# Pairwise dot products of two samples in one 54x54 matmul, in four parts per tile, with a store per tile

## The diff under test

- A dots matmul takes the 54 columns of two samples on both sides, in one half (64 columns) of the array; the two 27x27 blocks on its diagonal are the products, the other two blocks are not used. There are 64 such matmuls per tile instead of 128 of 27x27.
- A tile's dots go in four parts of 16 matmuls in place of two halves of 64, alternating between the two PSUM banks. Parts 0 and 2 are copied out by ScalarE, 1 and 3 by VectorE; each copy still moves 128x432 numbers, the unused blocks with them. A lookup stands between parts 1 and 2 in most tiles.
- The buffer of products holds one tile with 54 columns, and is stored tile by tile: four stores per tile of half the bytes each, in place of four per unit. The loads of ids are put at other places between them. The pairs still come back once per unit.
- Turns and lookups are dealt out anew between the dots; ScalarE takes the high part of a table one step sooner; the split of the first layer's weights comes after the second tile's dots in place of the first's; VectorE splits the pairs after its part 1 copy, and in the last unit before the dots. Columns of the dense vectors are laid out by tile.

```diff
-QUADRANT = 32
-SAMPLES_PER_GROUP = P // QUADRANT
+PAIRED = 2
+SIDES = 2
+SIDE = P // SIDES
+BOTH = PAIRED * VECTORS
+SAMPLES_PER_GROUP = SIDES * PAIRED
 GROUPS = P // SAMPLES_PER_GROUP
-UNIT_GROUPS = TILES_PER_UNIT * GROUPS
-HALVES = 2
-HALF_GROUPS = GROUPS // HALVES
+DOTS_PARTS = 4
+PART_GROUPS = GROUPS // DOTS_PARTS
+DOTS_BANKS = 2
+PARTS_PER_BANK = DOTS_PARTS // DOTS_BANKS
...
+def tile_dots(u, j, amid=None):
+    for part in range(DOTS_PARTS):
+        if part == DOTS_BANKS and amid is not None:
+            yield amid
+        yield "dots", u, j, part
...
-        for g in range(BANKFULS - 1):
-            yield "look up", u + 1, g
-            yield "turn", u, j, g
-        yield "turn", u, j, BANKFULS - 1
-        yield "look up", u + 1, BANKFULS - 1
-        yield "dots", u, j, 0
-        yield "look up", u + 1, BANKFULS
-        yield "dots", u, j, 1
+        for k, turns in enumerate(((0,), (1,), (2,), (3, 4), ())):
+            yield "look up", u + 1, k
+            for g in turns:
+                yield "turn", u, j, g
+        yield from tile_dots(u, j, ("look up", u + 1, 5))
...
-    products_store = products.rearrange("(n m) (s g) -> n m s g", m=VECTORS, g=UNIT_GROUPS)
-    products_store_tile = products.rearrange(
+    products_store = products.rearrange(
...
-        prods = sb("prods", [P, VECTORS, UNIT_GROUPS])
-        dense_t = sb("dense_t", [P, 2, SAMPLES_PER_GROUP, TILES_PER_UNIT, GROUPS])
+        prods = sb("prods", [P, BOTH, GROUPS])
+        dense_t = sb("dense_t", [P, 2, TILES_PER_UNIT, P])
...
-        dots = [pb(f"dots{b}", [P, HALF_GROUPS, QUADRANT]) for b in range(HALVES)]
+        dots = [pb(f"dots{b}", [P, PART_GROUPS, SIDE]) for b in range(DOTS_BANKS)]
...
+        def store_products(engine, j, s, stored):
+            first = s // PAIRED * SIDE + s % PAIRED * VECTORS
+            mine = s % PAIRED * VECTORS
             engine.dma_start(
-                products_store_tile[:, :, j, s, :], prods[quadrant(s), :, j * GROUPS : (j + 1) * GROUPS]
+                products_store[:, :, j, s, :], prods[first : first + VECTORS, mine : mine + VECTORS, :]
             ).then_inc(stored, 16)
+        def tile_out(engine, t):
+            for b in range(DOTS_BANKS):
+                engine.wait_ge(dots_read[b], (t + 1) * PARTS_PER_BANK)
...
-            def move_unit(u):
-                for b in range(HALVES):
-                    sp.wait_ge(dots_read[b], (u + 1) * TILES_PER_UNIT)
+            def store_tile(u, j):
+                tile_out(sp, u * TILES_PER_UNIT + j)
                 if u >= 1:
                     sp.wait_ge(pairs_landed, u * LOADS)
-                if u + 2 < UNITS:
-                    load_ids((u + 2) * ID_GROUPS + 1)
                 for s in range(SAMPLES_PER_GROUP):
-                    sp.dma_start(products_store[:, :, s, :], prods[quadrant(s), :, :]).then_inc(prods_stored, 16)
-                sp.wait_ge(prods_stored, (u + 1) * STORES)
+                    store_products(sp, j, s, prods_stored)
+            def load_unit(u):
+                sp.wait_ge(prods_stored, (u + 1) * TILES_PER_UNIT * STORES)
...
+                store_tile(u, 0)
                 load_dense(u + 1)
                 if u + 2 < UNITS:
                     load_ids((u + 2) * ID_GROUPS)
-                move_unit(u)
-            for b in range(HALVES):
-                sp.wait_ge(dots_done[b], LAST * TILES_PER_UNIT)
+                    load_ids((u + 2) * ID_GROUPS + 1)
+                store_tile(u, 1)
+                load_unit(u)
...
+        def part_out(part):
+            src = dots[part % DOTS_BANKS][:, :, :BOTH].rearrange("p g m -> p m g")
+            return prods[:, :, part * PART_GROUPS : (part + 1) * PART_GROUPS], src
+        def parts_done(u, j, part):
+            return (u * TILES_PER_UNIT + j) * PARTS_PER_BANK + part // DOTS_BANKS + 1
...
+            def dots_out(u, j, part):
+                act.wait_ge(prods_stored, (u * TILES_PER_UNIT + j) * STORES)
+                act.wait_ge(dots_done[0], parts_done(u, j, part))
+                nc.scalar.copy(*part_out(part)).then_inc(dots_read[0], 1)
...
+            split_table(1)
             for kind, *x in prologue_steps():
                 if kind == "look up":
                     u, k = x
-                    if k + 1 < ONE_HOT_TABLES:
-                        split_table(k + 1)
+                    if k + 2 < ONE_HOT_TABLES:
+                        split_table(k + 2)
...
-                            if x[2] == 0:
-                                if 1 <= u < LAST and j == 0:
-                                    split_pairs(u - 1)
-                                dots_out(u, j)
-                                if u == 0 and j == 0:
-                                    split_w1()
-                            elif (u, j) == (LAST, 1):
-                                last_tile_out(act)
+                            if x[2] == 0 and 1 <= u < LAST and j == 0:
+                                split_pairs(u - 1)
+                            if x[2] % DOTS_BANKS == 0:
+                                dots_out(*x)
+                            elif x == [0, 1, DOTS_PARTS - 1]:
+                                split_w1()
...
-            def dots_out(u, j):
-                if u >= 1 and j == 0:
-                    dve.wait_ge(prods_stored, u * STORES)
-                dve.wait_ge(dots_done[1], u * TILES_PER_UNIT + j + 1)
-                nc.vector.tensor_copy(*half_out(u, j, 1)).then_inc(dots_read[1], 1)
-            for b in range(HALVES):
+            def dots_out(u, j, part):
+                dve.wait_ge(prods_stored, (u * TILES_PER_UNIT + j) * STORES)
+                dve.wait_ge(dots_done[1], parts_done(u, j, part))
+                nc.vector.tensor_copy(*part_out(part)).then_inc(dots_read[1], 1)
...
+                        elif kind == "dots":
+                            if x == [LAST, 0, 0]:
+                                split_pairs(u - 1)
+                            if x[2] % DOTS_BANKS == 1:
+                                if tuple(x) in NEXT_LOOKUP:
+                                    one_hots(*NEXT_LOOKUP[tuple(x)])
+                                dots_out(*x)
+                            if x[2] == 1 and 1 <= u < LAST and j == 0:
+                                split_pairs(u - 1)
+                            if x == [0, 1, DOTS_PARTS - 1]:
                                 split_w1()
-                            if (u, j) in AFTER_DOTS:
-                                one_hots(*AFTER_DOTS[u, j])
-                            if u >= 1 and j == 0:
-                                split_pairs(u - 1)
-                            dots_out(u, j)
...
-            def dot_products(u, j, half):
-                q, t = u % 2, u * TILES_PER_UNIT + j
-                if half == 0:
+            def dot_products(u, j, part):
+                q, t, bank = u % 2, u * TILES_PER_UNIT + j, part % DOTS_BANKS
+                if part == 0:
                     turns = (t + 1) * BANKFULS
                     for b in range(2):
                         pe.wait_ge(turned_read[b], (turns + 1 - b) // 2)
                     if j == 0:
                         pe.wait_ge(acc_read, read_for[u])
                         if u == 0:
-                            pe.wait_ge(dots_blank, HALVES)
-                if t >= 1:
-                    pe.wait_ge(dots_read[half], t)
-                for x in range(HALF_GROUPS):
-                    for s in range(SAMPLES_PER_GROUP):
-                        at = ((half * HALF_GROUPS + x) * SAMPLES_PER_GROUP + s) * VECTORS
-                        vectors = E[:, q, j, at : at + VECTORS]
+                            pe.wait_ge(dots_blank, DOTS_BANKS)
+                if parts_done(u, j, part) >= 2:
+                    pe.wait_ge(dots_read[bank], parts_done(u, j, part) - 1)
+                for x in range(PART_GROUPS):
+                    for side in range(SIDES):
+                        at = ((part * PART_GROUPS + x) * SAMPLES_PER_GROUP + side * PAIRED) * VECTORS
+                        vectors = E[:, q, j, at : at + BOTH]
                         last = nc.tensor.matmul(
-                            dots[half][s * QUADRANT : s * QUADRANT + VECTORS, x, :VECTORS], vectors, vectors,
+                            dots[bank][side * SIDE : side * SIDE + BOTH, x, :BOTH], vectors, vectors,
                             start=True, stop=True,
                         )
-                last.then_inc(dots_done[half], 1)
+                last.then_inc(dots_done[bank], 1)
```

More of the change, by code:

```diff
@@ L103, in top1_row_order @@
     return list(range(DIM)) + list(range(DIM + PAIRS, 2 * DIM + PAIRS)) + pairs
+def tile_dots(u, j, amid=None):
[3 more added lines that the diff above has]
+        yield "dots", u, j, part
 def prologue_steps():
-    turns = {0: (0, 0), 2: (0, 1), 3: (0, 2), 4: (0, 3), 5: (0, 4), 7: (1, 0)}
+    turns = {1: (0, 0), 3: (0, 1), 4: (0, 2), 6: (0, 3), 7: (0, 4), 8: (1, 0)}
     for k in range(ONE_HOT_TABLES):
```

(131 more changed lines are left out.)

3 lines of the change are left out of this document (removed).

## The computation

```python
e = jnp.stack([tbl_f[ids[:, f]] for f in range(26)], axis=1)     # (2048, 26, 128)
combined = jnp.concatenate([dense[:, None, :], e], axis=1)       # (2048, 27, 128)
interactions = jnp.einsum('bnd,bmd->bnm', combined, combined)
z = jnp.concatenate([dense, interactions[:, triu_i, triu_j]], axis=1)
h = jnp.concatenate([z, dense], axis=1)                          # (2048, 607)
h = jnp.maximum(h @ W_top1 + b_top1, 0.0)                        # 512
h = jnp.maximum(h @ W_top2 + b_top2, 0.0)                        # 256
y = h @ W_top3
```

## The kernel as it stood

| what | before |
|---|---|
| median of 3 runs | 396.06 us |
| profiled execution, its own time | 395.26 us |
| its span in the trace | 393.5 us |
| mean granted TensorE clock | 0.965 of full speed |
| TensorE matmul (PE) busy | 339.9 us, 86% |
| TensorE weight load (PEld) busy | 316.2 us, 80% |
| VectorE (DVE) busy | 223.4 us, 57% |
| ScalarE (ACT) busy | 171.7 us, 44% |
| GpSimd (POOL) busy | 265.7 us, 68% |
| DMA packets | 47324, 31881 of them under 512 B |

### Its profile

How to read it: one execution, slowest core, us unless ns; L and a number is a source line. 1 busy time by engine, 2 the same in 40 slices (tenths; PEclk the granted TensorE clock), 3 DMA queues, 4 the chain that set the end, 5 groups by cost and what they waited for, 6 DMA issues and landing times.

```text
span 393.5 us, 14380 instructions
## 1 busy us (share of the span) xinstructions
PE 339.9 (86%) x6232; PEld 316.2 (80%) x6232; DVE 223.4 (57%) x664; ACT 171.7 (44%) x339; POOL 265.7 (68%) x282
## 2 busy tenths in 40 slices
PE   0686899998899989897999989998999999239597
PEld 0675679897889889796989989998989898238596
DVE  3798979998437864293738783596439560000000
ACT  2554444254442645263443545263527353323522
POOL 6777777777777777777777777777777777730010
PEclk9988999999999999999899999999999999859989
DMA  7998533364324533264324642363326422541230
GB/s 203 258 242 239 166 89 112 94 171 131 104 55 117 146 108 97 53 170 134 108 51 128 174 104 63 100 157 109 97 59 172 132 64 54 131 143 19 42 53 7
DMA packets 47324, 45.80 MB, mean 116 GB/s; under 512 B 31881, under 2 KB 37728, under 8 KB 47262
## 3 DMA queue, kind: packets, MB, share of 16 engines
q1 hardware_dynamic: 37612, 26.80, 25.3%
q0 software_dynamic: 8800, 17.95, 17.6%
q10 hardware_dynamic: 850, 0.15, 0.2%
HBM read 38.88 MB, written 5.98 MB: 114 GB/s over the span
## 4 chain that ended last, share of the span: by engine, by line
PE 70%; DMA 9%; issue 6%; DVE 5%; POOL 4%; SPq 3%; ACT 2%; DVEq 0%; ACTq 0%
PE acc L793 16%; PE acc L794 14%; PE dots L827 12%; PE acc L853 8%; PE acc L869 7%; PE turned L807 6%; POOL rows L454 4%; DVE one_hot L718 4%; PE acc L845 3%; DMA ids_spread<-one_hot_ids_in 3%; DMA products_scratch<-prods 3%; DMA rows<-table_in,ids_all 2%; SPq L513 2%; PE acc L903 2%; PE acc L881 2%
## 5 line engine op out<-in xcount | busy, mean ns | idle before, releaser
L454 POOL DMA_INDIRECT rows<-table_in,ids_all x272 | 263.2, 968 | 84.1 <-issue 77.4
L718 DVE TENSOR_SCALAR one_hot<-ids_spread,row_number 125x256 fp32r<-125x256 int32 x624 | 194.4, 386 | 80.2 <-PE acc L794 55.9
L793 PE MATMUL acc<-one_hot,table_hi 125*128 125x256 f32 x624 | 163.3, 300 | 17.6 <-DVE one_hot L718 16.6
L794 PE MATMUL acc<-one_hot,table_lo 125*128 125x256 f32 x624 | 154.9, 285 | 0.0
L793 PEld LDWEIGHTS acc<-one_hot,table_hi 125*128 125x128 f32 x624 | 121.2, 194 | 22.4 <-issue 11.4
L794 PEld LDWEIGHTS acc<-one_hot,table_lo 125*128 125x128 f32 x624 | 121.8, 195 | 0.3 <-issue 0.3
L607 ACT COPY E<-acc 128x128 f32<-128x128 f32 x144 | 46.3, 433 | 99.5 <-PE acc L794 99.5
L621 ACT COPY E<-turned 128x512 f32<-128x512 f32 (+1 forms) x80 | 82.7, 1058 | 4.2 <-PE turned L807 4.2
L827 PE MATMUL dots<-E 128*27 128x27 f32 x4096 | 55.0, 193 | 16.1 <-issue 10.5
L827 PEld LDWEIGHTS dots<-E 128*27 128x27 f32 x4096 | 45.1, 104 | 28.0 <-issue 21.0
L807 PE MATMUL turned<-identity,rows 128*128 128x128 f32 x288 | 44.4, 276 | 4.7 <-DMA rows<-table_in,ids_all 3.3
(11 more groups left out here) (40 smaller groups left out, 152.2 us busy)
## 6 DMA issues: line engine op xcount, KB each, us to landing
ids_spread<-one_hot_ids_in SPq DMA_DIRECT2D x24, 384.0 KB, 4.0
products_scratch<-prods SPq DMA_DIRECT2D x28, 182.2 KB
rows<-table_in,ids_all POOLq DMA_INDIRECT x272
E<-table_in SPq DMA_DIRECT2D x5, 448.0 KB
pairs_t<-products_scratch SPq DMA_DIRECT2D x14, 117.0 KB
late_stages<-table_in SPq DMA_DIRECT2D x2, 560.0 KB
rows<-dense_in SPq DMA_DIRECT2D x8, 128.0 KB, 2.4
pairs_t<-products_scratch SPq DMA_DIRECT2D x7, 104.0 KB
```

Of the source, the lines that this page charges most:

```text
L454: pool.indirect_dma_start(out=rows[:, j, n, :], out_offset=None, in_=tables[f], in_offset=bass.IndirectOffsetOnAxis(ap=ids_all[:, col : co ...
L718: nc.vector.tensor_scalar(one_hot[:r, i % ONE_HOT_RING, :], ids_spread[:r, n % ID_BUFFERS, k % PER_ID_GROUP, :], row_number[:r, kind, c : ...
L793: nc.tensor.matmul(bank[:, :UNIT], table_hi[:r, c0 + c, :], hot, start=(c == 0), stop=False)
L794: nc.tensor.matmul(bank[:, :UNIT], table_lo[:r, c0 + c, :], hot, start=False, stop=(c == chunks_of[k] - 1)).then_inc(one_hot_used, 1)
```

## Timing with the edit

The kernel now needs 4.1% less time.

The changed kernel takes 376.09 us (median of 4 runs, 375.82 to 378.38) against 395.07 us before (median of 4): ratio 0.959, 95% interval 0.954 to 0.963. Run again beside the later experiments it took 377.29 us against 392.94 us, ratio 0.962, interval 0.957 to 0.967. The time before also spreads more between runs (388.9 to 398.0 us over those sessions). Some executions of one kernel are over 1% slower than its others; medians and ranges here are of all runs, ratios of the fast ones alone.

A forecast was written before the change was run, and what follows sets the result against it. TensorE was taken to bound the kernel where the change acts: 14 to 24 us off the dots, 6 us back in stops, so 8 to 18 us off, 13 in the middle, giving 383 us, range 369 to 403.

The forecast's parts named there:

- A tile goes from 4.4 us to 2.9 to 3.5 us, which gives 14 to 24 us.: Dots on TensorE: 128 instructions per tile at 23 to 27 ns save 0.9 to 1.5 us per tile over 16 tiles.
- the 23 to 27 ns forecast: Dots on TensorE: expected time per 54-column instruction, with two halves of the array at work at once.
- 1.82 us, 14 ns per instruction, for an undisturbed half before: Dots before the change: a half of 128 instructions, taken as undisturbed, to show that parts of the array overlap.
- Fewer instructions should also shorten the gaps: Dots on TensorE: halving 4096 instructions to 2048 should shorten gaps put down to issue; no separate size given.
- The weight loads stay hidden and parts of the array overlap.: Dots on TensorE: condition for 23 to 27 ns per instruction, with weight loads of twice the columns hidden.
- The feared other side: Dots: weight loads do not overlap streaming or halves alternate; 35 to 45 ns per instruction, kernel 402 to 420 us; slower: 0.22.
- The store takes as long for half the bytes, so the pairs come no sooner and TensorE stops for 6 us in all.: Units' first tiles: 5.65 us store issue unchanged; part 2 waits for part 0's bank, about 1 us in six units.
- The 6 us of stops: First tiles of six units: TensorE stops about 1 us each while ScalarE's copy of part 0 is late.
- The further copies are free.: VectorE and ScalarE: 32 further copies of 0.5 to 0.6 us fall into idle time.
- 19 were put down in the middle: Dots on TensorE: middle of the forecast gain of 14 to 24 us over 16 tiles.

## Looking back

### Why the forecast of 383 us came out about right, with its terms wrong

**The main cause.** The change gained 19 us of span (393.5 to 374.3 us), 11.0 us of it in the dots, because TensorE hardly stops inside the dots any more. The array does not do the products faster. In the kernel before, the weight loads of the dots stood idle for 28.0 us, 21.0 us of it at "issue", where nothing that the profile shows was waited for; in the changed kernel it is 6.6 us and 2.7 us. Two parts of the change do this. Two samples in one 54x54 matmul, with 64 such matmuls per tile, are about half of the gain: with the 27x27 form put back into the changed kernel it took 384.8 us, ratio 0.980 (0.970 to 0.991) to the kernel before, against 0.959 and 0.962 with the paired form, so the form is about 2%, some 8 us. Stores per tile are most of the other half: put alone into the kernel before, they brought it to 387.1 us, ratio 0.986 (0.979 to 0.993), about 1.4%, 5.8 us, and 5.0 us of that is seen in the dots' matmuls (71.1 to 66.1 us with their idle time). The new order of turns and lookups with the earlier high parts was worth nothing alone (ratio 0.998, 0.993 to 1.003). The ratios of the pieces have intervals of 0.5 to 1% to each side, so the split between them is no finer than that.

**"A tile goes from 4.4 us to 2.9 to 3.5 us, which gives 14 to 24 us."** The rate was right and the size was not. A 54-column instruction takes 27.2 ns (1.74 us for 64), the slow end of the 23 to 27 ns forecast. The dots' matmuls with their idle time fell from 71.1 to 60.5 us, 10.6 us, of which 5.0 us are also there with quadrants and stores per tile alone. The mis-sized step was to set a bare rate after against an account before: the 4.4 us per tile held all busy and idle time, and by the same account a tile costs 3.8 us after (60.5 us over 16), not 3.5.

The forecast also took 1.82 us, 14 ns per instruction, for an undisturbed half before. It was not: its weight loads stop twice, for some 0.2 and 0.3 us. The one half without a stop took 1.20 us, 9.4 ns per instruction, against 1.74 us for the same products in the paired form. So the array itself is slower with the paired form; what it takes away is the stops, which made halves of up to 3.81 us before and 1.74 us every time after. "Fewer instructions should also shorten the gaps" stood in the forecast as an extra; it is the whole effect of the form.

**What the stops are.** Take the time from the start of one weight load of the dots to the next. In the kernel before, 69 of these steps are over 80 ns, and all the others are 8.7 ns on average. Ten of them are over 0.4 us, 12.5 us in all, and 59 are shorter, 15.0 us in all. With stores per tile alone the long ones are 7 with 6.0 us, and the short ones stay (63 with 15.9 us). In the paired form no step is over 80 ns, but for two of 0.14 us in its second profile.

The long stops fit the arrival of instructions. Over the five kernels with 27-column matmuls there are 38 of them, and 36 ended 1.2 to 1.6 us after a packet of the instruction queue had landed. For one, in the second tile of unit 2, the packet was under way from 159.07 to 160.30 us, the last weight load before the stop began at 160.21 us, and the next came here:

```profile
161.72 0.20 PEld L827 LDWEIGHTS dots<-E 128*27 128x27 f32 x16 [1.41 <-issue]
```

The Trainium skill, page "Runtime: NRT & Kernel Launch", section "Instruction fetch mechanics", says that instructions come in blocks of 16 KiB, 256 instructions, by a DMA queue of the sequencer's own, and that the cost of crossing into the next is mostly hidden. The first half agrees with the trace: TensorE's matmuls and weight loads, 12464 before and 8368 after, would fill 48.7 and 32.7 such blocks, and the instruction queue moved 49 and 33 packets of 16 KB. The second half does not for this stage: in the half without a stop, 128 matmuls with as many weight loads use up such a block in 1.20 us, while the six stops over 1 us in the kernel before ended 2.2 to 2.7 us after their packet had started, and gaps of up to 2.2 us are seen.

No run changed the supply of instructions alone, so that this is the cause rests on the times of the packets and on what halving the instructions did. What the short stops are stays open. So does why stores per tile halve the long ones with the same matmuls. Less congestion of the DMA engines was a candidate, but the stop just shown (1.31 us from matmul to matmul) stands in a stretch where their share was only 0.19.

A long stop can cost more than itself. After one of 1.5 us (183.7 to 185.2 us) the mean granted clock was 0.91 from 186.2 to 204.3 us, and TensorE took 18.1 us for what took 16.2 us a unit later at 1.00. Not each long stop had this: after one of 1.6 us at 227.1 us the clock stayed at 1.00. From 109.1 to 310.2 us the changed kernel ran at 1.00 throughout.

**"The weight loads stay hidden and parts of the array overlap."** Right. In the changed kernel two halves of the array together take an instruction in 27.2 ns, while one instruction's 54 columns alone would take 46 ns at the rate of the turns (an estimate from 0.11 us for 128). The Trainium skill, page "TensorEngine Tiling (Array Packing)", section "Key Properties", says that different tiles can load weights and multiply in parallel; the trace agrees. The same page of the Trainium skill, section "Instruction Overhead", says that a matmul of one column has the same latency as one of 60. If all parts of the array are at work at once, one of the four quadrants takes 37.6 ns for an instruction of 27 columns (4 times 9.4) and one of the two halves 54.4 ns for one of 54 (2 times 27.2), both estimates; by that the latency is not the same here, and no run has a single matmul of this kind by itself. The feared other side, halves that take turns at 35 to 45 ns, did not come; its sum, by its own terms, is 404 to 423 us rather than 402 to 420.

**"The store takes as long for half the bytes, so the pairs come no sooner and TensorE stops for 6 us in all."** Wrong in both parts. The issue of four stores fell from 5.65 to 3.70 us, and from first store to first load of pairs it went from 9.06 to 6.34 us, though the number of rows in a store stayed the same (27 x 27, of 128 bytes in place of 256). The pairs were split 2.5 us sooner, and ScalarE's wait for them in ordinary units (0.4 to 3.6 us in the kernel before) went. From the dots of one unit's second tile to those of the next, units 2 to 5 took 39.9 to 40.0 us without one wait of TensorE, against 41.3 to 45.5 us before. The 6 us of stops did not come. That the earlier pairs were a gain for TensorE in these units is not shown: before the change too it waited there for no pairs, but at issue in the dots (6.6 us from 118 to 333 us) and 1.2 us besides.

**"The further copies are free."** Right. VectorE's copies went from 9.7 to 19.4 us, and no wait of TensorE names them.

**What was not seen.** The last unit. There TensorE has no lookups to fill in, and waits both for the pairs of the unit before and for rows. Before, it waited 12.3 us for pairs and none for rows there; after, 2.6 and 6.7 us in one profile and 5.0 and 4.0 us in the other. The chain that ended last runs back through the gathers in the first of them, and it was tempting to call the gathers the new bound. With one unit's gathers left out the kernel took 375.3 us, ratio 0.960 against 0.962 for the changed kernel on a like chip: no gain, and the wait for pairs was 9.3 us. The two limits are nearly tied, so a gain needs both.

So 383 us was forecast and 376 measured by errors that partly cancel, which is luck: the dots gave 10.6 us where 19 were put down in the middle, the 6 us of stops did not come, and some 8 us came from places that the forecast had no term for, above all the start (3.9 us in one profile, 1.2 us in the other) and the stretch before the last unit's dots (3 us).

### What to carry to other kernels

Before valuing a change of form by an average time per tile, take the undisturbed case out of the timeline, and look at the weight loads as well as the matmuls to see that it is undisturbed. If the new form is no faster than the old one's undisturbed time, all that can be gained is the gaps, and whatever else shortens the gaps competes for the same gain. A matmul form that does twice the arithmetic with half the instructions can pay where very short matmuls follow each other, even where the array takes longer for the same products (1.74 us here against 1.20 us). The chain that ended last names one of several limits; before building on it, leave out the work that it names and see whether the time moves.

### What the runs showed of the hardware

- Four stores of half the bytes, with as many rows of 128 bytes in place of 256, took 6.3 us instead of 9.1 us from the first store to the load behind them, and 3.7 us instead of 5.65 us of issue. With twice the number of stores in a unit, 20,650 more DMA packets in all (67974 against 47324), a gather took no longer (965 ns against 968 ns).
- 27 columns in four quadrants ran at 9.4 ns per instruction where nothing stopped them, and at 13 ns or more, stops counted in, in the other halves of the kernel before; 54 columns in two halves ran at 27.2 ns.
- A sequence of 27-column matmuls shows gaps at "issue" of up to 2.2 us; with 54-column matmuls none was left. Of 38 stops over 0.4 us in five kernels, 36 ended 1.2 to 1.6 us after a 16 KB packet of instructions had landed.
